# Turning the reciprocal row sums of an attention kernel: 32x32 transposes and two DMAs in place of TensorE transposes

## The diff under test

The 16 reciprocals of a row are now written, in the order head then row tile, into the first half of a 32-column buffer. VectorE's 32x32 transpose turns each of the four blocks of partitions. SyncE stores the result in a scratch tensor in memory, [2, 32, 128], and loads it back broadcast over the 32 features of each head into `recipT`, which now has one buffer for each group. The spread on VectorE, the four TensorE transposes and ScalarE's copy from PSUM are gone, and with them two of the turns of the PSUM banks of `ps_misc`, so some waits on those banks change. SyncE's order of issue changes too: the stacking of heads is cut in pieces, with the stores and the loads of the reciprocals between them.

```diff
@@ -32,6 +32,7 @@
 BIG = 1e9
+BLOCK = 32
 HUGE = 3.0e38
@@ -51,9 +52,8 @@
-RECIP_1, TURN_H, Q_0, K_0, OUT_0, OUT_1, RECIP_0, Q_1, K_1, V_0, V_1 = 0, (1, 2), 3, 4, 5, 6, 7, 8, 9, 10, 11
+TURN_H, Q_0, K_0, OUT_0, OUT_1, Q_1, K_1, V_0, V_1 = (0, 1), 2, 3, 4, 5, 6, 7, 8, 9
 MIX_AT = (4, 4, 7, 7)
-RECIP_AT = (20, 1)
 TURN_H_AT = (3, 4)
@@ -126,9 +126,10 @@
-        recip = sb("recip", [P, GT])
-        recip_wide = sb("recip_wide", [P, R, GROUP, HD])
-        recipT = sb("recipT", [P, N])
+        recip = sb("recip", [P, 2, BLOCK])
+        recip_turned = sb("recip_turned", [P, 2, BLOCK])
+        recipT = sb("recipT", [P, 2, N])
+        recip_rows = nc.dram_tensor("recip_rows", [2, BLOCK, P], F32)
         attn_full = sb("attn_full", [P, 2, N])
@@ -154,8 +155,8 @@
         mixed = sem("mixed")
-        recip_made, recip_spread = sem("recip_made"), sem("recip_spread")
-        recipT_ready, recipT_made = sem("recipT_ready"), sem("recipT_made")
+        recip_made, recip_ready = sem("recip_made"), sem("recip_ready")
+        recip_stored, recip_loaded = ([sem(f"{n}{g}") for g in range(2)] for n in ("recip_stored", "recip_loaded"))
         divided, attn_hi_made, attn_lo_made = sem("divided"), sem("attn_hi_made"), sem("attn_lo_made")
@@ -216,12 +217,43 @@
                 sp.nop(nofuse=True)
-                for j in range(GROUP):
+                stack_heads(par, c, range(GROUP))
+            def stack_heads(par, c, heads):
+                for j in heads:
                     for s, (q_part, k_part) in enumerate(STACKING):
...
                                      src.bitcast(F32)).then_inc(stacked[GROUP * c + j], 16)
+            def wait_split(b, c):
+                sp.wait_ge(split_made, b * 4 + 2 * c + 2)
+                sp.nop(nofuse=True)
+            def store_recip(b, g, fresh):
+                sp.wait_ge(recip_ready, b * 2 + g + 1)
+                sp.nop(nofuse=True)
+                if not fresh:
+                    sp.wait_ge(recip_loaded[g], b * 16)
+                    sp.nop(nofuse=True)
+                sp.dma_start(recip_rows[g].rearrange("c (a q) -> a c q", q=BLOCK),
+                             recip_turned[:, g]).then_inc(recip_stored[g], 16)
+            def load_recip(b, g, fresh):
+                sp.wait_ge(recip_stored[g], b * 16 + 16)
+                sp.nop(nofuse=True)
+                if not fresh:
+                    sp.wait_ge(divided, b * 2 + g - 1)
+                    sp.nop(nofuse=True)
+                rows = recip_rows[g, :GT].rearrange("(j r) p -> j (r p)", j=GROUP)
+                sp.dma_start(recipT[:, g],
+                             rows.unsqueeze(1).to_broadcast([GROUP, HD, N])).then_inc(recip_loaded[g], 16)
@@ -232,18 +264,30 @@
                     load_x_when_free(b + 2)
+                store_recip(b, 0, first)
                 if not last:
...
                         sp.nop(nofuse=True)
-                    stack_half(b + 1, 1 - par, 0)
+                    wait_split(b + 1, 0)
+                    stack_heads(1 - par, 0, range(1))
+                load_recip(b, 0, first)
+                if not last:
+                    stack_heads(1 - par, 0, range(1, GROUP))
                 if not first:
...
                     load_residual(b + 1, 1 - par, first)
-                    stack_half(b + 1, 1 - par, 1)
+                    wait_split(b + 1, 1)
+                    stack_heads(1 - par, 1, range(2))
+                store_recip(b, 1, first)
+                if not last:
+                    stack_heads(1 - par, 1, range(2, 3))
+                load_recip(b, 1, first)
+                if not last:
+                    stack_heads(1 - par, 1, range(3, GROUP))
@@ -310,7 +354,8 @@
             pool.memset(minus_half[:], -0.5).then_inc(ident_made, 1)
-            pool.wait_ge(ident_made, 2)
+            pool.memset(recip[:], 0.0).then_inc(ident_made, 1)
+            pool.wait_ge(ident_made, 3)
             pool.affine_select(out=ident[:], in_=ident[:], compare_op=ALU.not_equal, fill=1.0, base=0,
@@ -358,13 +403,6 @@
-            def take_recipT(b, g, fresh):
-                act.wait_ge(recipT_ready, b * 2 + g + 1)
-                if not fresh:
-                    act.wait_ge(divided, b * 2 + g)
-                act.copy(recipT[:], bank((RECIP_0, RECIP_1)[g])).then_inc(recipT_made, 1)
             def slot(b, par, first, last):
@@ -372,11 +410,6 @@
                         take_turned(b, u, first)
-                    if not first:
-                        if u == RECIP_AT[1] + 1:
-                            take_recipT(b - 1, 1, False)
-                    if u == RECIP_AT[0] + 1:
-                        take_recipT(b, 0, first)
                     if not last:
@@ -403,7 +436,6 @@
             slots(act, slot)
-            take_recipT(NB - 1, 1, False)
@@ -485,22 +517,25 @@
                 dve.wait_ge(probs_made, b * TILES + GT * (g + 1))
-                dve.reciprocal(recip[:], sums[:, par, GT * g:GT * g + GT]).then_inc(recip_made, 1)
+                if fresh and g == 0:
+                    dve.wait_ge(ident_made, 4)
+                dve.reciprocal(recip[:, g, :GT].rearrange("p (j r) -> p r j", j=GROUP),
+                               sums[:, par, GT * g:GT * g + GT].rearrange("p (r j) -> p r j", j=GROUP)
+                               ).then_inc(recip_made, 1)
                 dve.wait_ge(recip_made, b * 2 + g + 1)
...
-                    dve.wait_ge(recipT_ready, b * 2 + g)
-                dve.tensor_copy(recip_wide[:], recip[:].rearrange("p (r j) -> p r j", j=GROUP)
-                                .unsqueeze(3).to_broadcast([P, R, GROUP, HD])).then_inc(recip_spread, 1)
+                    dve.wait_ge(recip_stored[g], b * 16)
+                dve.transpose(recip_turned[:, g], recip[:, g]).then_inc(recip_ready, 1)
...
                 dve.wait_ge(mixed, b * PAIRS + 2 * g + 2)
-                dve.wait_ge(recipT_made, b * 2 + g + 1)
+                dve.wait_ge(recip_loaded[g], b * 16 + 16)
                 if not isinstance(b, int) or b > 0:
                     dve.wait_ge(attn_lo_made, b * 2 + g - 1)
-                dve.tensor_tensor(attn_full[:, g], ps_mixed[:].rearrange("p r q -> p (r q)"), recipT[:],
+                dve.tensor_tensor(attn_full[:, g], ps_mixed[:].rearrange("p r q -> p (r q)"), recipT[:, g],
                                   ALU.mult).then_inc(divided, 1)
@@ -525,7 +560,7 @@
                         if u == INVERT_AT[g]:
-                            invert_sums(b, par, g, first and g == 0)
+                            invert_sums(b, par, g, first)
                     if u == DIVIDE_AT[1] and not first:
@@ -598,13 +633,13 @@
-            dve.wait_ge(recipT_made, NB * 2)
+            dve.wait_ge(recip_loaded[1], NB * 16)
             dve.wait_ge(out_ready, NB * 2 - 2)
...
                 dve.tensor_tensor(attn_full[:, 1, cols], (ps_mixed[:, 0:2], ps_end)[half]
-                                  .rearrange("p r q -> p (r q)"), recipT[:, cols], ALU.mult).then_inc(divided, 1)
+                                  .rearrange("p r q -> p (r q)"), recipT[:, 1, cols], ALU.mult).then_inc(divided, 1)
                 dve.wait_ge(attn_hi_made, NB * 2 + half)
@@ -684,14 +719,6 @@
-            def turn_recip(b, g):
-                pe.wait_ge(recip_spread, b * 2 + g + 1)
-                place = bank((RECIP_0, RECIP_1)[g])
-                for r in range(R):
-                    last = pe.transpose(place[:, r * P:r * P + P],
-                                        recip_wide[:, r].rearrange("p j d -> p (j d)"), ident[:])
-                last.then_inc(recipT_ready, 1)
             def turn_h(b, c):
@@ -721,16 +748,12 @@
-                if u == RECIP_AT[1]:
-                    pe.wait_ge(v_made, b * 2 + 3)
-                    turn_recip(b, 1)
                 for half in range(2):
...
                                 pe.wait_ge(attn_lo_made, b * 2 + 2)
-                                pe.wait_ge(recipT_made, b * 2 + 2)
                                 if next_projected:
@@ -742,14 +765,11 @@
                     if not loading:
-                        pe.wait_ge(v_made, b * 2)
+                        pe.wait_ge(v_made, b * 2 - 1)
                     turn_h(b, 0)
...
                     if not loading:
-                        if first:
-                            pe.wait_ge(v_made, b * 2 - 1)
-                        else:
-                            pe.wait_ge(recipT_made, b * 2 - 2)
+                        pe.wait_ge(v_made, b * 2)
                     turn_h(b, 1)
@@ -762,23 +782,19 @@
                             if part == 0 and half == 1:
-                                if loading:
-                                    pe.wait_ge(full_made, n + 2)
-                                elif first:
-                                    pe.wait_ge(recipT_made, b * 2 - 1)
-                                    pe.wait_ge(full_made, n + 2)
+                                if first:
+                                    pe.wait_ge(full_made, n + 1)
```

(19 more changed lines are left out.)

## The program it belongs to

```python
h = jnp.maximum(_layernorm(x, axis=-1), 0.0)
q = (h @ Wq + bq).reshape(b, n, H, HD)          # k and v likewise
scores = jnp.einsum('bqhd,bkhd->bhqk', q, k) / jnp.sqrt(jnp.float32(HD))
scores = scores + (1.0 - adj)[None, None, :, :] * -1000000000.0
attn = jax.nn.softmax(scores, axis=-1)
out = jnp.einsum('bhqk,bkhd->bqhd', attn, v).reshape(b, n, d)
x = x + out @ Wo + bo
```

## The kernel as it stood

| what | value |
| --- | --- |
| time, median of 3 runs | 756.45 us (756.43 to 756.62) |
| profiled execution, span | 757.6 us |
| TensorE (PE) busy | 728.6 us, 96% |
| ScalarE (ACT) busy | 641.3 us, 85% |
| VectorE (DVE) busy | 608.9 us, 80% |
| GpSimd (POOL) busy | 178.3 us, 24% |
| DMA queue q1 | 93.36 MB, 50.9% of 16 engines |
| DMA, issue to landing (median) | stacking 2.4 us, output 2.9 us, x or residual 3.3 us |
| mean granted TensorE clock | 0.986 |

### Its profile

The page is one execution under the profiler, slowest core; times in us unless marked ns, Lnnn a source line. Parts: engine busy times, 40 slices in busy tenths (PEclk is TensorE's granted clock), DMA queues, the critical chain, the costliest instruction groups (busy, mean ns, idle before and its releaser), DMA issues.

```text
span 757.6 us, 21087 instructions
## 1 busy us (share of the span) xinstructions
PE 728.6 (96%) x6080; PEld 560.1 (74%) x6080; DVE 608.9 (80%) x1650; ACT 641.3 (85%) x1539; POOL 178.3 (24%) x147
## 2 busy tenths in 40 slices
PE   7899999989999899998999999998999989999997
PEld 7667777767777677776777777776777777777775
DVE  5888878878788788877889778886888868797875
ACT  2698989879898798987899788997988979888995
POOL 1213222132411223221232311324122232121300
PEclk9999999999999999999999999999999999999999
DMA  6764466544466454566445565454565444655520
GB/s 208 173 150 117 99 161 141 138 109 109 126 141 161 106 122 109 128 163 143 106 113 129 132 142 139 107 130 114 131 145 133 116 111 117 168 112 118 133 59 29
DMA packets 48283, 96.36 MB, mean 127 GB/s; under 512 B 9872, under 2 KB 11152, under 8 KB 48016
## 3 DMA queue, kind: packets, MB, share of 16 engines
q1 hardware_dynamic: 47168, 93.36, 50.9%
q10 hardware_dynamic: 976, 1.31, 0.6%
HBM read 19.14 MB, written 8.39 MB: 36 GB/s over the span
## 4 chain that ended last, share of the span: by engine, by line
PE 88%; issue 5%; ACT 4%; DVE 1%; DMA 1%; POOL 0%; DVEq 0%; ACTq 0%; POOLq 0%
PE ps_turned L665 30%; PE ps_mixed L682 16%; PE ps_scores L649 15%; PE ps_misc L705 12%; PE ps_misc L716 11%; ACT probs L333 2%; PE ps_misc L698 2%; PE ps_misc L691 2%; ACT probsT L343 1%; DMA x_in<-in_x_dram 1%; DVE masked L453 0%; PE ps_scores L821 0%; PE ps_scores L644 0%; PE ps_scores L682 0%; PE ps_misc L849 0%
## 5 line engine op out<-in xcount | busy, mean ns | idle before, releaser
L453 DVE CUSTOM_DVE_ANT_0 masked<-ps_scores,mask 128x512 f32<-128x512 f32 x512 | 347.1, 685 | 129.2 <-PE ps_scores L649 85.2
L333 ACT ACTIVATE probs<-masked,negmax 128x512 f32<-128x512 f32 x512 | 371.6, 727 | 43.6 <-DVE negmax L453 26.0
L665 PE MATMUL ps_turned<-ident,probs 128*128 128x128 f32 x2048 | 319.4, 279 | 6.6 <-ACT probsT L343 5.8
L665 PEld LDWEIGHTS ps_turned<-ident,probs 128*128 128x128 f32 x2048 | 246.0, 142 | 103.1 <-issue 53.4
L343 ACT COPY probsT<-ps_turned 128x512 f32<-128x512 f32 x384 | 223.0, 581 | 48.6 <-PE ps_turned L665 46.4
L649 PE MATMUL ps_scores<-stack 128*128 128x512 f32 x508 | 218.2, 429 | 13.8 <-issue 12.9
L682 PE MATMUL ps_mixed<-probsT,v 128*32 128x256 f32 x2016 | 134.9, 385 | 0.0
L294 POOL TENSOR_TENSOR attnT<-attn_full,attnT 128x512 fp32r<-128x512 f32 x31 | 40.1, 1294 | 319.5 <-DVE attnT L511 319.5
L649 PEld LDWEIGHTS ps_scores<-stack 128*128 128x128 f32 x508 | 97.2, 191 | 23.6 <-issue 14.8
L333 ACT ACTIVATION_READ_ACCUMULATOR probs<-masked,negmax 128x1 f32 x512 | 99.7, 195 | 0.0
L286 POOL TENSOR_TENSOR split<-full,split 128x512 fp32r<-128x512 f32 x60 | 78.4, 1317 | 69.7 <-DVE split L479 69.7
(11 more groups left out here) (57 smaller groups left out, 498.5 us busy)
## 6 DMA issues: line engine op xcount, KB each, us to landing
stack<-split SPq DMA_DIRECT2D x512, 128.0 KB, 2.4
x_in<-in_x_dram SPq DMA_DIRECT2D x16, 512.0 KB, 3.3
residual<-in_x_dram SPq DMA_DIRECT2D x16, 512.0 KB, 3.3
out_dram<-residual SPq DMA_DIRECT2D x32, 256.0 KB, 2.9
probsT<-in_adj_dram ACTq DMA_DIRECT2D x1, 1024.0 KB, 9.4
probsT<-in_L_gnn_Wq_dram SPq DMA_DIRECT2D x1, 256.0 KB, 4.6
probsT<-in_L_gnn_Wk_dram SPq DMA_DIRECT2D x1, 256.0 KB, 7.0
probsT<-in_L_gnn_Wv_dram SPq DMA_DIRECT2D x1, 256.0 KB, 4.9
```

The source lines that it names most:

```text
L333: act.activation(probs[:, w % RING], masked[:, w % RING], ACT.Exp, scale=-1.0, bias=negmax[:, w:w + 1], accum_out=sums[:, par, w:w + 1]).t ...
L453: dve.tensor_tensor_reduce(out=masked[:, w % RING], in0=ps_scores[:, w % SCORE_BANKS], in1=mask[:, r], scale=-1.0, scalar=HUGE, op0=ALU.ad ...
L665: last = pe.transpose(ps_turned[:, u % 2, k], probs[:, u % RING, k * P:k * P + P], ident[:])
```

## Timing with the edit

Run time went up by 16.2%.

The changed kernel takes 878.43 us (877.32 to 883.49, 4 runs) against 756.54 us before (756.43 to 756.72, 4 runs): ratio 1.162, 95% interval 1.158 to 1.166. It is slower by 122 us, 8 us for each of the 15 blocks that follow the first.

What follows compares the result with a forecast made beforehand. The prediction took TensorE to bound the kernel in mid-run, so only work leaving its stream counted. Its sum was 756.5 - 18.5 (transposes) + 3 (longer end) + 4 (VectorE's waits) = 745 us, range 737 to 757.

Steps and rivals of the forecast that it cites:

- a gain as the likely case: Whole kernel: 745 us against 756.5 before; chances given as faster 0.78, same 0.06, slower 0.16.
- the step that failed: Second division of each block: VectorE waits 2 to 3 us, mostly absorbed; 0.3 us for each of 15 blocks, some 4 us.
- The duration of the load: Store and load of reciprocals through memory: 2.4 to 2.9 us each, by the table's nearest transfers.
- The second half's stackings: SyncE's queue in the block shown: they start about 1.4 us later, for a store and a load ahead of them.
- What absorbs a wait: VectorE at the second division: it masks three tiles ahead, so most of its 2 to 3 us wait is absorbed.
- TensorE's gain: TensorE's stream: 128 transposes leave, 32 groups of four at 0.6 us each, 19 us; expected gain 17 to 19 us.
- the premise that whatever leaves TensorE's stream counts in full: Mid-run, TensorE busy 96%: only what leaves its stream counts directly; VectorE's and ScalarE's savings count nothing beyond slack.
- The end: End of the run: a store and a load precede the first division, moving it from 749.79 to near 752.8, about 3 us.
- The strongest way to the other side: Each block: second reciprocals land 4 us late, 1.5 us passes to TensorE; with the longer end, about 763 us.

## Afterwards

### Why the prediction was wrong

Forecast were 745 us (737 to 757) and a gain as the likely case; measured were 878.4 us, 122 us more than before.

**The main cause: VectorE waits 4 to 10 us in each block, 6.9 us in the mean, for the second load of reciprocals.** The load is slow, and it stands at the end of a long chain on SyncE's queue. The prediction had this wait as 2 to 3 us a block with most of it absorbed, 4 us in all. That is the step that failed. In the changed kernel the division waits 106 us in total, ScalarE 137.5 us for VectorE behind it, and TensorE 73.1 us. With the division on a constant and all transfers kept, the kernel took 788.5 us: the divisions' waits, the one at the end included, are worth 90 of the 122 us. Two parts of the step were wrong.

- *The duration of the load.* It was taken as 2.4 to 2.9 us from the nearest transfers. It took 7.3 us from issue to use in the block examined, and held up everything queued behind it: outputs landed in 5.6 us instead of 2.9, so the next residual's load, GpSimd's low parts and the next stackings were late. The second half's stackings start 28.3 us after the first reciprocals instead of 25.0, so 3.3 us later, where 1.4 us were forecast. Its tail runs at a DMA share of 0.2 of 16 engines, about three to four. The load's source is a broadcast of 4 rows to 32 partitions each, with 4 as its outermost dimension. Cut into four loads of 32 partitions, same bytes and same rows, the kernel took 783.8 us in spite of six more issues a block; with a quarter of the bytes it took 762.9 us. The Trainium skill states the rule (DMA: Bandwidth & Descriptors, "Why a DMA increments its semaphore by 16 and not by 1"): the number of engines is the largest up to 16 that divides the slowest dimension of both access patterns. By this rule it would be 4 for this load and 16 for one of 32 partitions. The tail at 0.2 and the run with the cut loads agree. The diff showed the 4, and the prediction makes nothing of it.
- *What absorbs a wait.* VectorE masks three tiles ahead, and this lead was taken as a cushion for each block. But the chain begins on VectorE itself, at the first reciprocals of tile 15, and ends on it at tile 8 of the next block. It is a loop: 44.4 us of chain and 8.9 us from the division to the next first reciprocals are, rounded, 53.2 us, and no lead shortens that. VectorE had done its own part of the 44.4 us after 36.4. During the wait TensorE worked 3.5 of 8.1 us. With the second store and load moved ahead of the stackings the kernel took 773.1 us, and with GpSimd's bias addition taken out of the chain, transfers untouched, 774.4 us: each breaks or shortens the loop, and each gives back over 100 us.

**The collision with GpSimd's work was not forecast.** Late residuals push GpSimd's additions and subtractions into VectorE's normalisation. Two rows of 0.73 us together then took 2.74 us. With the division on a constant, TensorE waited 19.2 us for the normalised rows, against 1.5 us with the transfers gone as well: a large part of the 32 us that stayed. With the bias addition moved away the rows never exceeded 0.415 us. With both edits, the loads cut by head and issued early, the collision still came in 8 cases and cost TensorE 8.8 us; the kernel took 764.2 us, the fastest that computes everything. The Trainium skill has a rule that fits (SBUF — State Buffer, "Who interferes with whom"): GpSimd and a VectorE operation in a two-port mode exclude each other for a whole instruction. The trace agrees in that a row beside GpSimd's work takes over three times as long (up to 1.45 us for 0.41); whether the normalisation runs in such a mode, and which port it is, no run here shows.

**TensorE's gain was mis-sized: 19 us forecast, 5 us measured.** Without any transfer and with the division on a constant the kernel took 751.2 us. The removed transposes were counted by busy time, 0.6 to 0.67 us a group. The next matmul starts 0.35 us after a group's start, and between the two profiles busy time fell by 11.1 us. Of these 7.3 us turned up again as idle time, at least in part in waits for ScalarE's copies from PSUM. So the premise that whatever leaves TensorE's stream counts in full was too simple. Why ScalarE's copies come late there, no run tests.

**The end** grew by 4.9 us (from the last reciprocals to the first division behind them 7.7 us in place of 2.8), forecast were 3.

**The strongest way to the other side**, named in advance, was the second reciprocals landing 4 us late in every block with 1.5 us a block passed on, 763 us. It was the right mechanism with both sizes too small: VectorE stands 6.9 us a block, and the kernel loses 8.1 us a block, collision and clock included.

Without the transfers and with the division on a constant the change is 5 us faster than before, so the transfers and the waits for them cost 127 us (878.4 less 751.2). Some 90 us of it are the divisions' waits, with the slower clock behind them and the longer end. The other 37 us are there although no division waits. Between the profiles of these two runs with a constant lie 35.6 us: 17.7 us more wait of TensorE for normalised rows, and 14.8 us more busy time, at a mean granted clock of 0.965 in place of 0.984. No run isolates what the clock costs by itself.

### What to carry to other kernels

Before a DMA is priced by others of its size, look at the outermost dimension of both its sides and at what is queued behind it; a broadcast with 4 outermost was served by about 4 of 16 engines, and cutting it by that dimension gave back 95 us. Before a wait is called absorbed, follow its chain back: if it starts on the engine that waits, it is a loop whose length sets the period, and the gain is in shortening a link: an earlier issue, or a helper's work moved out, each gave back over 100 us here. And price an operation taken from a pipelined TensorE by the distance to the next start, not by its busy time, and then ask what it will wait for instead: here 19 us on paper were 5.

### What the runs showed of the hardware that was not expected

- The same 256 KB in the same rows of 2 KB: with 4 rows outermost in one transfer, a tail at 0.2 of the DMA engines and 5.6 us for the outputs behind it; as four transfers of 32 partitions, no tail and 2.5 us. The four cost SyncE about 1.8 us of issue in place of 0.6.
- VectorE's `tensor_scalar` of 128x256 f32 takes 0.41 us, and up to 1.45 us (2.3 us with the division on a constant) while GpSimd's tensor operations run; masking, with one operand in PSUM, stayed at 0.685 us.
- Behind a pause of 8 us in which TensorE worked 3.5 us, at a mean granted clock of 0.86, the clock over the next 8.8 us was 0.74; over the 36 us before the pause it was 1.00.
- VectorE's 32x32 transpose of 128x32 f32 takes 0.21 us, against 0.85 us for the spread that it replaces. The engines' part of the new route was as cheap as it looked.
